# Second ranking through copies on ScalarE, weight fold spread over the first ranking, 528 tiles sorted instead of 512

## The chip, the cores and the metric

The program runs on one core of a Trainium2 chip. Five engines share it: TensorE (PE in the rows; PEld is its weight load), VectorE (DVE), ScalarE (ACT), GpSimd (POOL) and SyncE (SP, which only issues DMAs here). Each runs its own list of instructions in order, and semaphores tie them together. The metric is the device time of one execution in microseconds, the median of several runs.

## The reference

The input is a table of 6250 nodes with 256 features each, and 100,000 directed edges (src, dst). The output is computed in two steps, each added to its input.

```
h      = layernorm(x)
a_in   = mean over edges into a node of   (h @ W_in.T  + b_in )[src]
a_out  = mean over edges out of a node of (h @ W_out.T + b_out)[dst]
gi, gh = concat(a_in, a_out) @ W_ih.T + b_ih,   h @ W_hh.T + b_hh
x      = x + GRU gate(gi, gh, h)                  # reset, input and new gate
x      = x + mixture of experts(layernorm(x))     # 6 experts of 3 layers, the best 2 per node
```

The kernel folds W_in and W_out into W_ih (the weight fold): it averages rows of h itself and multiplies by the folded weights afterwards.

## The kernel before, in words

**Nodes and tiles.** Nodes are taken in 49 buckets of 128. Edges are taken in tiles of 128: 782 tiles hold the 100,000 edges, and NS = 784 columns are laid out for them, so that an array of one number per edge is 128 partitions by 784 columns. About 16 tiles of edges belong to one bucket.

**Two directions.** The mean over edges is made twice, once by dst (direction 0) and once by src (direction 1). For each, the edges have to be sorted by bucket. The sort has two parts.

*Ranking* gives each edge its place in the sorted list. `payloads`, `count_keys`, `slot_counts` and `slot_bases` count the edges of each bucket. Then `place_keys` goes over the NB = 50 buckets. For bucket b, DVE marks the edges of the bucket in `onehot` (128 x 784, f16; four buckets ahead, GROUP), PE makes the place that each edge would have (four matmuls into a pair of PSUM banks, two pairs taken in turn), and DVE merges the places of the marked edges into `position` with copy_predicated. A merge waits for its place (`place_summed`) and for itself (`merged`); the place two buckets on waits for the merge, which frees the banks. `slots_and_rows` splits a place into a slot and a row.

*Sorting* moves each edge's payload (its source node and the number within the bucket) to its place. In direction 0, 512 tiles (SORTED_TILES) go by matmul: for each tile DVE makes `row_word` and, for two tiles of a group of four, the slot steps; ACT makes the slot steps of the other two (`slot_steps`); PE multiplies them, four matmuls per tile, into four PSUM banks. Groups run in turns of four (`first_groups`, `first_columns`): FIRST_TURNS turns, and then ROW_TURNS = 3 turns after each of ten groups of rows of the layer norm. The other 272 columns go by POOL: one indirect DMA per column writes its 128 payloads into a list in HBM at `list_at`. When all have landed and the last part of the row table is stored, SP reads the list back (`raw_list`), and `decode_rows` on DVE adds it to what PE has summed. In direction 1 all 784 columns go by matmul.

**The fold.** `fold_weights` on PE makes 12 products in fp32 for each of two parts. Part 0 stands between places 24 and 25 of direction 0, part 1 behind the last place. ACT copies each part out of PSUM (`fold_done`). The sort in direction 0 comes behind part 1 on PE, and ACT's slot steps come behind its copies.

**Gathers and sums, direction 0.** After the decode POOL gathers, tile by tile, the row of each edge's source node from a table of split rows in HBM into a ring of 16 tiles in SBUF. A batch is four tiles. PE sums the rows of each bucket (`bucket_sum`): for each batch of the bucket a visit of eight matmuls with marks that DVE has made (`first_onehots`, `more_onehots`). The visits of a bucket but its last free ring slots (`slot_done`), for which POOL waits. DVE and ACT then make the mean (`mean_a`, `hi_mean_step`, `spill_mean`), and ACT issues its store.

Beside the sums of buckets 0 to 7, in `rank_bucket`, the ranking of direction 1 is done in chunks (COUNT_CHUNKS, PLACE_CHUNKS): DVE takes a chunk of places before the mean of the bucket before, and one behind the marks of the bucket's further visits; PE takes them before its visits and before the bucket's last visit. Bucket 2 has five places, buckets 3 to 7 nine each. ACT makes only the means there; behind the ranking (`ranked`) it issues the loads of the expert weights. From bucket 8 on the sorting of direction 1 stands beside the sums (`sort_bucket`: three groups of four tiles, the visits, two groups).

**After that** the gathers of direction 1 follow, with the gates and the routing beside them, and then the experts.

## Time and profile before

| what | value |
|---|---|
| time, median of 3 runs | 3040.43 us (3040.27 to 3041.02) |
| time of the profiled execution | 3047.64 us |
| its span, first to last instruction | 3045.6 us |
| TensorE matmul busy | 2501.0 us, 82% |
| GpSimd busy | 2136.2 us, 70% |
| VectorE busy | 1771.6 us, 58% |
| ScalarE busy | 1213.4 us, 40% |
| mean granted TensorE clock | 0.922 of 2.4 GHz |

All views are of one profiled execution, in microseconds from its first instruction. A busy share is an average over stages that have different limits, so the stages are read one by one: ranking of direction 0 up to 119 us, its sort up to 472, gathers of direction 0 from 503 to 1569, of direction 1 up to 2583, experts up to the end. The view of waits names, for the time that an engine stood idle, what ended it; "issue" is time in which it waited for nothing that the profile shows.

### The profile page before, as it was taken

What the parts mean: (1) busy time and instruction counts of PE and PEld (TensorE: products, weight loads), DVE (VectorE), ACT (ScalarE), POOL (GpSimd) and SP (SyncE); (2) the same over time, 40 slices, a digit from 0 to 9 for tenths busy, and PEclk for the clock granted to TensorE, in tenths of its full rate; (3) what the DMA queues carried; (4) which work ended last, traced back from release to release, by engine and by line L of the source; (5) the groups of instructions that cost most, each with busy time, mean ns of one, the idle gap of its engine ahead of it and who ended that gap; (6) DMA issues with size and microseconds to landing.
All of it is one profiled execution on the core that took longest, in us unless ns stands there. A gap on an engine that the chain in (4) does not pass through costs nothing. (4 is left out here: it accounts for less than half of the span.)

```text
span 3045.6 us, 60812 instructions
## 1 busy us (share of the span) xinstructions
PE 2501.0 (82%) x14509; PEld 1546.6 (51%) x14510; DVE 1771.6 (58%) x5419; ACT 1213.4 (40%) x1940; POOL 2136.2 (70%) x2101
## 2 busy tenths in 40 slices
PE   5899994667899998988958887888788887599895
PEld 2355552223445454544525555555555555377774
DVE  8877775765555555555635666667576766522221
ACT  6377770005666666666601111111111211044443
POOL 0377776765777777777777777777777777267875
PEclk9999997878999999999968999999899999599998
DMA  5011101335333333333334444444444444135553
GB/s 170 10 35 38 50 18 51 100 88 158 106 107 108 105 106 101 107 107 106 109 112 122 130 130 128 123 126 126 129 129 126 128 124 120 41 62 80 79 79 52
DMA packets 176190, 298.86 MB, mean 98 GB/s; under 512 B 49731, under 2 KB 121412, under 8 KB 176070
## 3 DMA queue, kind: packets, MB, share of 16 engines
q0 software_dynamic: 104512, 234.02, 29.6%
q10 hardware_dynamic: 49718, 41.41, 4.3%
q1 hardware_dynamic: 21840, 22.20, 2.3%
q14 instruction: 89, 0.73, 0.1%
q8 instruction: 31, 0.51, 0.1%
HBM read 255.56 MB, written 41.91 MB: 98 GB/s over the span
## 5 line engine op out<-in xcount | busy, mean ns | idle before, releaser
L441 POOL DMA_INDIRECT ring<-split_rows,live x782 | 784.5, 1003 | 289.1 <-issue 233.2
L441 POOL DMA_INDIRECT over<-split_rows,gather_row x782 | 774.8, 991 | 238.5 <-issue 231.3
L1640 PE MATMUL bank<-over,over 128*128 128x393 f16 x5184 | 897.8, 333 | 15.7 <-ACT over L615 15.7
L1640 PEld LDWEIGHTS bank<-over,over 128*128 128x128 f16 x5184 | 505.3, 99 | 385.0 <-ACT over L615 16.7
L615 ACT ACTIVATE over<-live,live 128x788 f16<-128x788 f16 x588 | 504.0, 938 | 258.4 <-PE bank L1640 175.5
L402 POOL DMA_INDIRECT list<-sort,sort x272 | 283.0, 1040 | 204.7 <-DVE sort L979 114.8
L1716 PE MATMUL bank<-over,dense 128*128 x976 | 290.9, 401 | 159.2 <-SPq L529 87.4
L1716 PE MATMUL bank<-ring,dense 128*128 x976 | 288.3, 403 | 115.0 <-SPq L529 70.3
L1717 PE MATMUL bank<-ones_col,dense 128*128 128x1 f16 x1952 | 331.8, 170 | 0.0
L995 DVE TENSOR_SCALAR over<-iota_cols,live,live 128x128 f32<-128x128 f16 x784 | 233.4, 350 | 139.6 <-PE bank L1640 139.4
L607 ACT ACTIVATE hi_mean<-bank,inv_count 128x256 f32<-128x256 f32 x98 | 46.5, 475 | 580.2 <-DVE inv_count L1118 323.7
L1716 PEld LDWEIGHTS bank<-over,dense 128*128 x976 | 98.7, 101 | 322.3 <-issue 241.1
L615 ACT ACTIVATE over<-live,sort 128x788 f16<-128x788 f16 x256 | 226.3, 942 | 69.7 <-PE bank L1640 68.3
L1716 PEld LDWEIGHTS bank<-ring,dense 128*128 x976 | 99.2, 102 | 265.7 <-issue 177.1
L1964 PE MATMUL bank<-over,over 128*128 128x256 f32 x864 | 207.2, 404 | 29.6 <-issue 29.2
L469 POOL DMA_INDIRECT out<-over,dense x108 | 175.0, 1620 | 76.6 <-issue 51.4
L1780 PE MATMUL bank<-dense,dense 128*128 128x256 f32 (+1 forms) x588 | 225.2, 383 | 0.0
L1094 DVE TENSOR_TENSOR dense<-live,node_key 128x512 f32 x244 | 169.0, 693 | 93.0 <-DVE dense L1121 37.7
L995 DVE TENSOR_SCALAR over<-iota_cols,sort,sort 128x128 f32<-128x128 f16 x512 | 163.1, 342 | 83.4 <-PE bank L1640 82.5
L1781 PE MATMUL bank<-w_gate_low,dense 128*128 128x256 f32 (+1 forms) x588 | 209.9, 357 | 0.0
L1782 PE MATMUL bank<-dense,dense 128*128 128x256 f32 (+1 forms) x588 | 207.3, 353 | 0.0
L1964 PEld LDWEIGHTS bank<-over,over 128*128 128x128 f32 x864 | 175.2, 204 | 59.5 <-issue 32.8
(305 smaller groups left out, 3518.7 us busy)
## 6 DMA issues: line engine op xcount, KB each, us to landing
norm<-in_x SPq DMA_DIRECT2D x20, 640.0 KB
ring<-split_rows,live POOLq DMA_INDIRECT x782
over<-split_rows,gather_row POOLq DMA_INDIRECT x782, 2.7
split_rows<-over SPq DMA_DIRECT2D x10, 640.0 KB, 3.4
dense<-in_x ACTq DMA_DIRECT2D x50, 128.0 KB, 2.2
dense<-in_edge_means ACTq DMA_DIRECT2D x50, 128.0 KB, 2.9
out<-dense ACTq DMA_DIRECT2D x25, 256.0 KB, 2.4
routed_rows<-dense ACTq DMA_DIRECT2D x25, 256.0 KB
```

What stands on the lines that cost most here:

```text
L402: g.indirect_dma_start(out=lists[0][:], out_offset=bass.IndirectOffsetOnAxis(ap=list_at[:, t_:t_ + 1], axis=0), in_=payload[:, 0, t_:t_ + ...
L441: g.indirect_dma_start(out=rings[d][:, i % ring_slots[d], :], out_offset=None, in_=table[:], in_offset=bass.IndirectOffsetOnAxis(ap=gather ...
L469: g.indirect_dma_start(out=out[:], out_offset=bass.IndirectOffsetOnAxis(ap=token[:, 2 * i + h:2 * i + h + 1], axis=0), in_=result[:, i % S ...
L615: a.activation(out_, iota_half, ACT.Sign, scale=-1.0, bias=slot_of[d][:, bass.ds(t, 1)]).then_inc(S["column_ready"], 1)
L995: ins = e.tensor_scalar(words, iota_cols[:, 0:P], row_of[d][:, bass.ds(t, 1)], pay_word[d][:, bass.ds(t, 1)], ALU.is_equal, ALU.mult)
L1640: ins = t.matmul(bank[h][:, 0:HS + 1], rows_(half), slots(h), start=False, stop=False, skip_group_check=True)
L1716: summed = t.matmul(sums[k][:, :], oh, rows, start=False, stop=False, skip_group_check=True)
L1717: ins = t.matmul(counts[k][:, 0:1], oh, ones_col[:], start=False, stop=False, skip_group_check=True)
L1780: t.matmul(o, a_hi, b_hi, start=first, stop=False, skip_group_check=True)
L1781: t.matmul(o, a_hi, b_lo, start=False, stop=False, skip_group_check=True)
L1782: return t.matmul(o, a_lo, b_hi, start=False, stop=last, skip_group_check=True)
L1964: ins = t.matmul(stream_bank[k][:, m * 2 * P:(m + 1) * 2 * P], w_stage[:, k, n_, c, m * P:m * P + P], right[:, k, c, :], start=(c == 0), s ...
```

## The change

It has four parts.

- **Fold.** `fold_weights` becomes `fold_product`, one product at a time. The places of direction 0 are made one by one, and behind those that FOLD_AFTER lists stands one product: part 0 behind places 1, 3, ... 23, part 1 behind places 28, 30, ... 44 and 45, 46, 47.
- **Sorted and scattered tiles.** SORTED_TILES becomes 528 (FIRST_TURNS 3), and the scatter goes up to TILES = 782 instead of NS = 784, so 254 columns are scattered. In direction 0 `slots_and_rows` makes the scattered columns first, with `list_at`, and then the sorted ones.
- **Places of direction 1.** ACT copies each place from PSUM into one of six buffers in SBUF (`copy_places`, COPIES), where slot steps and row words lie in other stages. DVE merges from the copy. The place two buckets on waits for ACT's copy (`place_copied`) instead of the merge, and a copy waits for the merge of six buckets before. Marks are made five buckets ahead (AHEAD) instead of four, in both directions.
- **Chunks.** PLACE_CHUNKS become ten chunks of five. On DVE both chunks of a bucket stand behind the marks of its further visits (`two_places`); PE keeps one before its visits and one before the last. Buckets 3 to 6 have ten places, buckets 2 and 7 five. On ACT the copies stand around the means. The clearing of the sort banks of direction 1 waits for the last copy instead of the last merge.

```diff
@@ -41,7 +41,7 @@
 KEY = 256
-SORTED_TILES = 512
+SORTED_TILES = 528
 TILES = -(-EDGES // P)
@@ -67,10 +67,13 @@
 CREDIT = 2
-FIRST_TURNS = 2
+FIRST_TURNS = 3
 ROW_TURNS = 3
+FOLD_AFTER = (tuple(range(1, 24, 2)), (*range(28, 45, 2), 45, 46, 47))
 COUNT_CHUNKS = ((0, 4), (4, 7), (7, 10), (10, 13))
-PLACE_CHUNKS = (0, 5, 10, 14, 19, 23, 28, 32, 37, 41, 46, 50)
+PLACE_CHUNKS = tuple(range(0, 51, 5))
+AHEAD = 5
+COPIES = 6
 SORT_BUCKET = 8
@@ -167,6 +170,9 @@
         onehot_at = SORT_BUFS // 2
+        place_copy = [over(region_at + 4 * (LIVE - sort_words) + 4 * k * NS if k < 4 else row_words_at + 4 * (k - 4) * NS,
+                           [2, HS]) for k in range(COPIES)]
+        assert 4 * NS <= onehot_at * STEPS // 2 and (COPIES - 4) * NS <= SORT_BUFS * P
         iota_half = carve("live", [STEPS], F16)
@@ -398,7 +404,7 @@
-            for t_ in range(SORTED_TILES, NS):
+            for t_ in range(SORTED_TILES, TILES):
@@ -517,7 +523,7 @@
-            sp.wait_ge(scatter_landed, (NS - SORTED_TILES) * 16)
+            sp.wait_ge(scatter_landed, (TILES - SORTED_TILES) * 16)
@@ -653,8 +659,22 @@
 
-            for j in range(SORT_BUCKET - 1):
-                spill_mean(j, j % 2)
+            def copy_places(n_):
+                for b in range(PLACE_CHUNKS[n_], PLACE_CHUNKS[n_ + 1]):
+                    act.wait_ge(S["place_summed"], NB + b + 1)
+                    if b >= COPIES:
+                        act.wait_ge(S["merged"], NB + 2 + b - COPIES + 1)
+                    a.copy(place_copy[b % COPIES], pairs[b % 2][:, :, 0:HS]).then_inc(S["place_copied"], 1)
+
+            spill_mean(0, 0)
+            spill_mean(1, 1)
+            copy_places(0)
+            for j in range(3, SORT_BUCKET - 1):
+                copy_places(2 * j - 5)
+                spill_mean(j - 1, (j - 1) % 2)
+                copy_places(2 * j - 4)
+            copy_places(9)
+            spill_mean(SORT_BUCKET - 2, SORT_BUCKET % 2)
             act.wait_ge(S["ranked"], 2)
@@ -959,28 +979,35 @@
                 e.tensor_copy(base_digits, s1).then_inc(S["base_ready"], 1)
-                for b in range(GROUP):
+                for b in range(AHEAD):
                     onehot(b, b, iota_bucket)
...
                 for b in range(first, last):
-                    if b + GROUP < NB:
-                        onehot(b + GROUP, (b + GROUP) % 8, iota_bucket)
-                    v.wait_ge(S["place_summed"], d * NB + b + 1)
+                    if b + AHEAD < NB:
+                        onehot(b + AHEAD, (b + AHEAD) % 8, iota_bucket)
+                    if d == 0:
+                        v.wait_ge(S["place_summed"], b + 1)
+                        places = pairs[b % 2][:, :, 0:HS]
+                    else:
+                        v.wait_ge(S["place_copied"], b + 1)
+                        places = place_copy[b % COPIES]
                     e.copy_predicated(two(position), two(slot_step[:, onehot_at + b % 8, 0:NS].bitcast(U16)),
-                                      pairs[b % 2][:, :, 0:HS]).then_inc(S["merged"], 1)
+                                      places).then_inc(S["merged"], 1)
                     v.wait_ge(S["merged"], d * NB + b + 3)
...
             def slots_and_rows(d):
-                step(e.tensor_copy(s0, position))
-                e.tensor_single_scalar(s1, s0, 7, ALU.arith_shift_right)
-                step(e.tensor_single_scalar(s2, s0, P - 1, ALU.bitwise_and))
-                if d == 0:
-                    e.scalar_tensor_tensor(out=list_at, in0=s2, scalar=float(2 * NS), in1=s1,
-                                           op0=ALU.mult, op1=ALU.add).then_inc(S["list_at_ready"], 1)
-                    v.wait_ge(S["list_at_ready"], 1)
-                e.tensor_copy(slot_of[d], s1)
-                step(e.tensor_copy(row_of[d], s2))
+                sorted_, scattered = (slice(0, NS if d else SORTED_TILES), slice(SORTED_TILES, TILES))
+                for cols in (sorted_,) if d else (scattered, sorted_):
+                    step(e.tensor_copy(s0[:, cols], position[:, cols]))
+                    e.tensor_single_scalar(s1[:, cols], s0[:, cols], 7, ALU.arith_shift_right)
+                    step(e.tensor_single_scalar(s2[:, cols], s0[:, cols], P - 1, ALU.bitwise_and))
+                    if cols is scattered:
+                        e.scalar_tensor_tensor(out=list_at[:, cols], in0=s2[:, cols], scalar=float(2 * NS),
+                                               in1=s1[:, cols], op0=ALU.mult, op1=ALU.add
+                                               ).then_inc(S["list_at_ready"], 1)
+                e.tensor_copy(slot_of[d][:, sorted_], s1[:, sorted_])
+                step(e.tensor_copy(row_of[d][:, sorted_], s2[:, sorted_]))
                 v.sem_inc(S["ranked"], 1)
@@ -1162,8 +1189,12 @@
 
+            def two_places(n_):
+                place_chunk(n_)
+                place_chunk(n_ + 1)
+
             def last_place():
-                place_chunk(10)
+                place_chunk(9)
                 slots_and_rows(1)
@@ -1171,8 +1202,8 @@
             for j in range(3, SORT_BUCKET - 1):
-                rank_bucket(j, lambda: place_chunk(2 * j - 5), lambda: place_chunk(2 * j - 4))
-            rank_bucket(SORT_BUCKET - 1, lambda: place_chunk(9), last_place)
+                rank_bucket(j, lambda: None, lambda: two_places(2 * j - 5))
+            rank_bucket(SORT_BUCKET - 1, lambda: None, last_place)
             for part in range(3):
@@ -1573,19 +1604,24 @@
             pe.sem_inc(S["list_used"], 1)
-            def fold_weights(n_):
+            def fold_product(n_, m):
                 bc = b_conv[:].rearrange("p (a c m) -> p a c m", a=2, c=2)
                 lo_, hi_ = ((0, 2 * D), (2 * D, G3))[n_]
-                for i in range(4):
-                    t.matmul(banks[7][0:2, 0:hi_ - lo_], bc[:, i // 2, i % 2, :], w_ih_raw[:, i, lo_:hi_],
-                             start=(i == 0), stop=(i == 3))
-                for c in range(2):
-                    for o, first, last in ((banks[4 + c][:, 0:2 * D], 0, 2 * D),
-                                           (banks[6][:, c * D:c * D + D], 2 * D, G3)):
-                        for k in range(2):
-                            ins = t.matmul(o, w_conv[:, 2 * n_ + k, c * P:c * P + P],
-                                           w_ih_raw[:, 2 * n_ + k, first:last], start=(k == 0), stop=(k == 1))
-                ins.then_inc(S["fold_summed"], 1)
+                if m == 0 and n_ == 0:
+                    pe.wait_ge(S["fold_in"], 11 * 16)
+                if m == 0 and n_ == 1:
+                    pe.wait_ge(S["fold_done"], 1)
+                if m < 4:
+                    t.matmul(banks[7][0:2, 0:hi_ - lo_], bc[:, m // 2, m % 2, :], w_ih_raw[:, m, lo_:hi_],
+                             start=(m == 0), stop=(m == 3))
+                    return
+                c, part, k = (m - 4) // 4, (m - 4) // 2 % 2, m % 2
+                o, first, last = ((banks[4 + c][:, 0:2 * D], 0, 2 * D),
+                                  (banks[6][:, c * D:c * D + D], 2 * D, G3))[part]
+                ins = t.matmul(o, w_conv[:, 2 * n_ + k, c * P:c * P + P],
+                               w_ih_raw[:, 2 * n_ + k, first:last], start=(k == 0), stop=(k == 1))
+                if m == 11:
+                    ins.then_inc(S["fold_summed"], 1)
 
@@ -1613,7 +1649,10 @@
                     pe.wait_ge(S["onehot_ready"], d * 2 * NB + NB + b + 1)
-                    pe.wait_ge(S["merged"], d * NB + b + 1)
+                    if d == 0:
+                        pe.wait_ge(S["merged"], b + 1)
+                    elif b >= 2:
+                        pe.wait_ge(S["place_copied"], b - 1)
                     for h in range(2):
@@ -1627,12 +1666,11 @@
             pe.wait_ge(S["spread_ready"], 4)
-            place_keys(0, 0, NB // 2)
-            pe.wait_ge(S["fold_in"], 11 * 16)
-            fold_weights(0)
-            place_keys(0, NB // 2, NB)
-            pe.wait_ge(S["fold_done"], 1)
-            fold_weights(1)
+            for b in range(NB):
+                place_keys(0, b, b + 1)
+                for n_ in range(2):
+                    if b in FOLD_AFTER[n_]:
+                        fold_product(n_, FOLD_AFTER[n_].index(b))
 
@@ -1752,9 +1790,10 @@
             rank_bucket(2, lambda: slot_prefix(1), first_place)
-            for j in range(3, SORT_BUCKET):
+            for j in range(3, SORT_BUCKET - 1):
                 rank_bucket(j, lambda: place_chunk(2 * j - 5), lambda: place_chunk(2 * j - 4))
-            pe.wait_ge(S["merged"], 2 * NB + 2)
+            rank_bucket(SORT_BUCKET - 1, lambda: place_chunk(9), None)
+            pe.wait_ge(S["place_copied"], NB)
             clear_sort()
```

## Rows read from the trace of the kernel before

**Rows 1.** Page, costliest groups on POOL: count | busy, mean ns | idle before, releaser.

```profile
L441 POOL DMA_INDIRECT ring<-split_rows,live x782 | 784.5, 1003 | 289.1 <-issue 233.2
...
L402 POOL DMA_INDIRECT list<-sort,sort x272 | 283.0, 1040 | 204.7 <-DVE sort L979 114.8
```

**Rows 2.** Waits of POOL in 500:760, 760:1569, 1569:2600: us, times, longest.

```profile
POOL ring L441 <- PE bank L1716: 41.2, 8, 17.7
...
POOL ring L441 <- PE bank L1716: 7.2, 8, 1.3
...
POOL over L441 <- PE bank L1716: 6.7, 22, 0.3
```

**Rows 3.** Timeline, last scatter to first gather: start, us, engine, line [idle before].

```profile
494.45 0.96 POOL L402 DMA_INDIRECT list<-sort,sort  x1 [0.30 <-issue]
496.60 0.33 SPq L521 DMA_DIRECT2D sort<-list  x1
499.91 0.26 DVE L1034 TENSOR_SCALAR live<-bank 128x96 f32<-128x96 f32 x1 [27.22 <-DMA sort<-list]
...
502.94 0.98 POOL L441 DMA_INDIRECT ring<-split_rows,live  x1 [7.53 <-DVE live L1048]
```

**Rows 4.** Timeline, sort of direction 0: first and last work of PE and DVE.

```profile
123.34 0.47 DVE L995 TENSOR_SCALAR over<-iota_cols,sort,sort 128x128 f32<-128x128 f16 x1 [0.58 <-DVE sort L983]
...
127.79 343.82 PE L1640 MATMUL bank<-over,over 128*128 128x393 f16 x2044 [1.45 <-ACT over L615]
...
462.95 1.49 DVE L894 TENSOR_TENSOR over<-over,over 128x1280 f16<-128x1280 f32 x1
...
472.45 0.24 DVE L1021 TENSOR_SCALAR live<-iota_cols,first_place 50x128 f16<-50x128 f16 x1
```

**Rows 5.** Timeline of DVE, bucket 3 to bucket 4 in the second ranking.

```profile
576.34 0.30 DVE L1085 TENSOR_SCALAR node_key<-iota_cols,bucket_key 128x128 f32<-128x128 f16 x1 [1.40 <-issue]
...
594.41 1.03 DVE L970 COPY_PREDICATED sort<-over,bank 128x784 f32<-128x784 uint16 x1 [3.71 <-PE bank L1621]
...
601.22 0.29 DVE L1085 TENSOR_SCALAR node_key<-iota_cols,bucket_key 128x128 f32<-128x128 f16 x1 [1.40 <-issue]
```

**Rows 6.** Timeline around the fold's first part, in the first ranking.

```profile
79.64 5.43 PE L1586 MATMUL bank<-ring 128*128 128x512 f32 x16
...
85.58 0.57 ACT L601 COPY w_gate<-bank 128x512 f32<-128x512 f32 x1
...
85.77 1.03 DVE L970 COPY_PREDICATED sort<-over,bank 128x784 f32<-128x784 uint16 x1 [7.29 <-PE bank L1621]
```

**Rows 7.** Timeline, last five merges of the first ranking to the first scatter.

```profile
113.70 5.29 DVE L970 COPY_PREDICATED sort<-over,bank 128x784 f32<-128x784 uint16 x5
...
119.03 0.57 DVE L975 CAST sort<-sort 128x784 int32<-128x784 f32 x1
...
120.71 0.98 DVE L979 SCALAR_TENSOR_TENSOR sort<-sort,sort 128x784 int32<-128x784 int32 x1
...
122.56 1.24 POOL L402 DMA_INDIRECT list<-sort,sort  x1 [114.84 <-DVE sort L979]
```

**Rows 8.** Windows: us, busy of PE, PEld, DVE, ACT, POOL, PE clock, DMA.

```profile
34.00:42.00 8.00, 0.44 (x4) 0.32 (x5) 7.12 (x24) 6.95 (x32) 0.00 (x0) 0.68 0.33 98
42.00:47.00 5.00, 5.00 (x16) 1.78 (x14) 4.50 (x8) 4.94 (x23) 0.00 (x0) 0.50 0.48 128
...
575.00:676.00 101.00, 66.89 (x320) 25.78 (x320) 67.53 (x112) 1.90 (x4) 64.39 (x66) 0.78 0.31 90
```

**Rows 9.** Page, DMA issues: count, KB each, us from issue to landing.

```profile
split_rows<-over SPq DMA_DIRECT2D x10, 640.0 KB, 3.4
```

**Rows 10.** Timeline, end of the second ranking to POOL's next gather.

```profile
694.05 4.23 DVE L970 COPY_PREDICATED sort<-over,bank 128x784 f32<-128x784 uint16 x4 [3.77 <-PE bank L1621]
...
702.33 9.72 ACTq L662 DMA_DIRECT2D dense<-in_e_w  x3
...
724.39 0.95 POOL L441 DMA_INDIRECT ring<-split_rows,live  x1 [17.66 <-PE bank L1716]
```

More of the change, by code:

```diff
@@ L309, in gnn_moe_program @@
                  "dve_step onehot_ready onehot_used slots16_ready slot_prefix_ready base_ready "
-                 "list_at_ready list_zeroed list_in  merged place_summed ranked sort_ready sort_used column_ready half_ready receivers_ready "
+                 "list_at_ready list_zeroed list_in  merged place_summed place_copied ranked sort_ready sort_used column_ready half_ready receivers_ready "
                  "decoded  turn owners_marked owners_summed rows_landed slot_done "
```

## The prediction

> **What bounds the kernel now.** I read the waits of GpSimd (POOL) first, as POOL has the longest single job: one indirect DMA for each of 782 tiles of gathered rows, in two directions. A gather takes 1.003 us plus an issue gap of about 0.3 us (233.2 / 782) [rows 1], and in the first direction POOL waits for TensorE (which must free ring slots) 41.2 us in total before 760 us, then only 7.2 us up to 1569 us and 6.7 us in the whole second direction [rows 2]. So behind those waits POOL is the bound, and whatever makes it leave the last of them earlier by x makes the end come earlier by x. Two things stand ahead of that, and the reader is to see both: the first gather starts only at 502.94 [rows 3], and then come the 41.2 us, 17.7 of them in one piece.
>
> The first gather waits for the edge list, which has two makers. POOL scatters 272 tiles one by one; the last goes out at 494.45, SyncE reads the list back at 496.60, and VectorE (DVE) goes on at 499.91, after 27.22 us with nothing to do [rows 3]. TensorE sorts the other 512 tiles and is busy without a break from 127.79 to 471.61 [rows 4]; DVE's last work beside it ends at 472.69. The scatters are 27 us late against the sort: this is the first wait that the change touches.
>
> In the ranking of the second direction (buckets 2 to 7, to 698 us) the loop on DVE needs 24.88 us for a bucket [rows 5], where POOL needs 16 gathers, 16 x 1.30 = 20.8 us. POOL is ahead there and waits.
>
> **The change, part by part.** Sums are made inside the profiled execution: 3047.64 us, its span 3045.6. The median shown, 3040.43, is 7.2 us less; I take the gain of the sum off the median unchanged.
>
> *Fold behind single places.* Today twelve fp32 products of the weight fold stand in one block in the middle of the first ranking, and the merge after it comes 7.29 us late [rows 6]. The twelve others come after the last place, and the sort cannot start before them and before ScalarE's (ACT's) copies of them. In the new order one product follows every second place. The merges go at (113.70 - 85.77) / 20 = 1.396 us each (20 lie between the two rows) [rows 6, 7]; of that TensorE uses about 0.67 us for a place, four matmuls as for a tile of the sort (343.82 / 511) [rows 4]. The second part of the block, four products of 512 columns and four of 256, takes 5.43 us [rows 6], so 0.9 for a wide one, and two places and a product are 2.2 us in 2.8. So the 7.29 us go. The cover is thin in two places. At the start TensorE runs at 1.2 GHz, clock 0.50 in 42 to 47 us, with 16 matmuls in 5.00 us [rows 8]: a place lasts 1.25 us and a wide product 1.8, and the one behind place 1 makes the third merge wait about 1.3 us. At the end products 9 to 11 stand behind places whose merges go at 1.06 us: 0.1 us. Bounds: nothing lost to 2.5 us. The last merge then ends at 118.99 - 7.29 + 1.4 = 113.1.
>
> *Slots and rows.* Now six operations of 784 columns, from 119.03 to 122.76 [rows 4, 7] (DVE then waits 0.58 us up to its first sort operation at 123.34). New: four on 254 columns, five on 528, 22% fewer columns and three starts more. I take 3.4 us (ends 2.9 and 4.2): sort data is ready at 116.5. The list addresses are the first four, about 1.3 us instead of 2.66 (ends 0.9 and 2.7), so the first scatter goes at about 115.3 instead of 122.56, as POOL follows 0.87 us behind.
>
> *Where the sort starts.* Today the matmuls flow only from 127.79 [rows 4], behind the second fold and ACT's copies; one tile done before counts, so the flow starts at 127.1 in effect. New: 0.58 us from rows ready to DVE's first operation as today, 0.75 us for its tile, 117.8. That is 9.3 us earlier.
>
> *528 and 254 tiles.* 16 tiles more at 0.673 us are 10.8 us, so the sort ends at 471.6 - 9.3 + 10.8 = 473.1. DVE's tail stays 1.1 us behind it: 474.2. The scatters lose 18 x 1.372 = 24.7 us ((494.45 - 122.56) / 271) and start 7.3 us earlier: the last at 462.4, its list readable 5.46 us later by today's rows. But SyncE has the last table store in front of the readback: DVE's low half now ends at 464.44, is stored about 3.4 us later and read back in another 3.3 [rows 3, 4, 9], which moves with the sort to 472.7. That still is 1.5 us before DVE. So what is late next is the sort, not the scatters: decode at 474.2 instead of 499.91, **25.7 us** earlier. I take 25 for part of a possible slow start (below); bounds 20 to 27.
>
> *Second ranking through ACT.* ACT copies each place out of PSUM into one of six buffers, and DVE merges from there. TensorE then waits for ACT's copy of two places before, not for the merge, so its five places ahead of a bucket's sums no longer pace DVE. Today a bucket's 24.88 us are 9 merges x 1.396 = 12.56, a wait for TensorE of 3.71, and 8.61 of key, marks and mean [rows 5]. New: 10 merges in buckets 3 to 6, 13.96 + 8.61 = 22.57, the wait gone. Bucket 7 has five merges left, without marks, at 1.06 us: 7.2 (8.61 without the gap ahead of the key) + 5.3 = 12.5. From 576.34 on that is 4 x 22.57 + 12.5 = 102.8 against 694.05 + 4.23 - 576.34 = 121.9 today [rows 5, 10]: 19.1 less. Against it: the first place passes through ACT, 0.9 us; and where TensorE is at half clock (mean 0.78 here [rows 8]) its visits and ten places take nearly the cycle, 0.5 us for each of four buckets. The copy has no row; the nearest is ACT's copy of 512 columns from PSUM, 0.57 us [rows 6], so 0.57 to 0.87 for 784, under the 1.396 of a merge: hidden. ACT is nearly idle there, 1.90 of 101 us [rows 8]; behind the copies in its order stand the bucket means, for which DVE waits, but a bucket's first five places are copied while DVE still merges, about 2 us before the mean. If that cover goes, see the last rival. The merge from SBUF has no row either: between 0.57, if it ran like the cast of 784 columns, and the 1.02 of today; the nearest is the three-operand operation in SBUF, 0.98 [rows 7]. I take 0.98, 1.8 us less over 45 merges. Sum 19.1 - 0.9 - 2.0 + 1.8 = **18 us**; bounds 5 and 26.
>
> By the Trainium skill, VectorE: DVE Perf Modes, rules for kernel authors, one either accepts the slow rate from PSUM or copies to SBUF first if many operations follow; here one follows each copy, so by the rule the copy pays nothing in DVE's own time, and the 0.98 beside 1.02 agrees. What it would make of the whole is the first rival.
>
> *From the last merge on nothing changes.* From 698.28 the chain runs over slots and rows, ACT's 9.72 us of issuing weight loads, three groups of sorting and the first visit of bucket 8, and POOL goes on at 724.39, 26.1 us later [rows 10]. POOL's own work up to there is 724.39 - 502.94 - 41.2 = 180.2 us, and the new chain leaves it 221.5 - 18 = 203: it still waits some 23 us, so the whole 18 arrive.
>
> Sum: 25 + 18 = 43, some of it rounded down; 3040.4 - 43 = **2997 us**.
>
> **The rivals.** *The copies only add a stage.* For: TensorE, ACT and DVE become three in a row, and the wait of 3.71 us could be one for marks or rows that stays. Against: the five places ahead depend on marks already made. Then the ranking gives nothing: 3040.4 - 25 = 3015.
>
> *TensorE starts the sort at half clock.* For: it was idle before 42 us (0.44 us busy in 8) and then ran 5.0 us at 0.50 [rows 8]; the new sort follows about 3.7 us without work, which the fold fills today. Against: clearing matmuls stand in between. Five us at half speed cost 2.5 us, all on the path, as the sort ends last: 25.7 - 2.5, 2999 us. By the Trainium skill, TensorE: Matmul & The Clock Gate, Part 1, an idle TensorE is throttled until activity releases it; the rows around 42 us agree.
>
> *Merges from SBUF at double rate.* 0.57 instead of 0.98 takes 18 us off DVE; but then POOL's 20.8 us per bucket bounds it, 1.8 us x 4 and 2 in bucket 7 further: about 2988. Against: it has three operands in fp32, and the row with such operands shows 0.98.
>
> *ACT's order closes a loop (slower).* DVE's mean needs ACT's mean, which stands behind five copies, which need TensorE's five places, behind the last visit and the five places before. If none of it overlaps DVE's merges, the loop at half clock is 2 x 5 x 1.25 + 0.9 (the last copy) = 13.4 us more in each of five buckets: 67 - 43 = 24 slower, 3064. It decides from 43 / 5 = 8.6 us of wait per mean on. For: the order in ACT's program is fixed. Against: the marks for those places are made up to 14 us ahead of the mean.
>
> **How the numbers follow.** Forecast 0.61, around 2997 (own range 2990 to 3005); copies only add 0.13; half clock 0.14; double rate 0.08; closed loop 0.04. The range goes from 2986 (double rate, no loss at the start) to 3015 (no gain in the ranking); left out are the closed loop and the tails of the others, up to 0.2. Below 0.2%, 6 us, a measurement of this kernel can't tell a change. All but the closed loop are faster: 0.95; same 0.01, slower 0.04.
>
> **What would show it.** The twelve-product block's gap of 7.29 is gone and merges before 113 us have no idle time over 1.5 us; matmuls of the sort flow from about 118 us and end near 473; POOL's last scatter goes before 465 and DVE no longer waits for the list but for the sort; decode starts at 474 +- 3. In the ranking the key of a bucket comes every 22 to 23 us, the merges take 0.98, copies under 0.9; POOL's long wait ends about 680. The prediction is wrong if decode starts after 480, if the keys stay 25 us apart, or if POOL shows new waits after 700 us.

## The result and the profile after

The changed kernel takes 2996.76 us, the median of 2995.95 to 2999.83, against 3040.72 us before (3040.27 to 3041.26): a ratio of 0.9857, 95% interval 0.984 to 0.9874, or 44.0 us less. The profiled execution took 2996.77 us. The forecast was 2997.

The first rows are the page's costliest groups on POOL (count | busy us, mean ns | idle us before, what ended it), the next its waits from 460 to 760 us (total, times, longest).

```profile
L447 POOL DMA_INDIRECT ring<-split_rows,live x782 | 793.9, 1015 | 265.3 <-issue 233.4
...
L408 POOL DMA_INDIRECT list<-sort,sort x254 | 267.8, 1054 | 188.8 <-DVE sort L1006 106.3
```

```profile
POOL ring L447 <- PE bank L1754: 13.6, 3, 13.0
```

Against [rows 1] POOL stands 24 us less idle before its gathers, but each gather is 12 ns longer; against [rows 2] 41.2 us of waits for ring slots have become 13.6. Both are taken up below.

The timeline of the changed kernel, first ranking to first gather (start, us, engine, line, [idle before]):

```profile
45.71 1.04 DVE L995 COPY_PREDICATED sort<-over,bank 128x784 f32<-128x784 uint16 x1 [0.62 <-PE bank L1660]
...
113.74 1.31 POOL L408 DMA_INDIRECT list<-sort,sort  x1 [106.29 <-DVE sort L1006]
...
116.16 19.10 PE L1678 MATMUL bank<-over,over 128*128 128x393 f16 x103 [3.72 <-DVE over L1025]
...
439.73 33.28 PE L1678 MATMUL bank<-over,over 128*128 128x393 f16 x197
...
462.90 1.13 POOL L408 DMA_INDIRECT list<-sort,sort  x1 [0.30 <-issue]
...
469.27 0.33 SPq L527 DMA_DIRECT2D sort<-list  x1
...
473.95 0.26 DVE L1061 TENSOR_SCALAR live<-bank 128x96 f32<-128x96 f32 x1 [0.22 <-DVE live L1048]
...
476.98 0.98 POOL L447 DMA_INDIRECT ring<-split_rows,live  x1 [12.95 <-DVE live L1075]
```

The 27.22 us in front of the decode [rows 3] are 0.22 us, and they are DVE's own: the list is read back under the end of the sort. The sort's last matmul ends at 473.01, and DVE's work beside it ends last. Decode starts at 473.95 instead of 499.91. TensorE's sort follows 3.72 us without work, and the windows show what that costs (length, busy us and count on PE, PEld, DVE, ACT, POOL, then the granted clock):

```profile
116.00:118.00 2.00, 1.84 (x6) 0.89 (x7) 2.00 (x9) 2.00 (x4) 1.61 (x2) 0.50 0.05 8
118.00:120.00 2.00, 2.00 (x9) 0.98 (x8) 2.00 (x9) 2.00 (x3) 1.48 (x2) 0.62 0.01 0
120.00:124.00 4.00, 4.00 (x25) 2.31 (x24) 4.00 (x15) 4.00 (x6) 3.39 (x3) 1.00 0.02 0
```

At clock 1.00 there are 25 matmuls in 4 us, ahead of that 15. So the start at half clock, one of the rivals, did happen.

Next the second ranking, DVE and POOL in bucket 3, and then its end:

```profile
574.82 0.29 DVE L1112 TENSOR_SCALAR node_key<-iota_cols,bucket_key 128x128 f32<-128x128 f16 x1 [1.40 <-issue]
...
583.33 1.03 DVE L995 COPY_PREDICATED sort<-over,over 128x784 f32<-128x784 uint16 x1
584.05 1.09 POOL L447 DMA_INDIRECT ring<-split_rows,live  x1 [0.30 <-issue]
584.73 1.03 DVE L995 COPY_PREDICATED sort<-over,over 128x784 f32<-128x784 uint16 x1
585.45 1.10 POOL L447 DMA_INDIRECT ring<-split_rows,live  x1 [0.30 <-issue]
586.14 1.03 DVE L995 COPY_PREDICATED sort<-over,over 128x784 f32<-128x784 uint16 x1
586.85 1.11 POOL L447 DMA_INDIRECT ring<-split_rows,live  x1 [0.30 <-issue]
...
597.01 0.29 DVE L1112 TENSOR_SCALAR node_key<-iota_cols,bucket_key 128x128 f32<-128x128 f16 x1 [1.39 <-issue]
...
648.41 5.32 DVE L995 COPY_PREDICATED sort<-over,over 128x784 f32<-128x784 uint16 x5
...
657.90 10.01 ACTq L682 DMA_DIRECT2D dense<-in_e_w  x3
...
668.28 7.69 ACT L621 ACTIVATE over<-live,live 128x788 f16<-128x788 f16 x9 [24.22 <-issue]
...
680.51 1.25 POOL L447 DMA_INDIRECT ring<-split_rows,live  x1 [13.00 <-PE bank L1754]
```

A bucket takes 22.2 us instead of 24.88 [rows 5], and no merge in it waits for TensorE. POOL resumes (makes its next gather behind the long wait at the end of the ranking) at 680.51, 43.9 us before the 724.39 of [rows 10], which is about the gain of the medians. The spans of the two profiled executions differ by 50.6 us; the 6.7 us beyond lie behind 680 us and are about the 7.2 us by which the execution profiled before stood above its median.

### The profile page after: what moved, and what is told of

The parts are those of the page before. It is cut to its first block and busy times, and to the rows that moved or that the text cites. A ratio compares the mean times of both kernels' runs of the same rounds, so it can differ in the third digit from the quotient of the medians.

```text
span 2995.0 us, 61130 instructions
## 1 busy us (share of the span) xinstructions
PE 2501.6 (84%) x14573; PEld 1553.9 (52%) x14574; DVE 1777.3 (59%) x5446; ACT 1259.9 (42%) x1998; POOL 2125.4 (71%) x2083
## 5 line engine op out<-in xcount | busy, mean ns | idle before, releaser
L447 POOL DMA_INDIRECT ring<-split_rows,live x782 | 793.9, 1015 | 265.3 <-issue 233.4
L1678 PEld LDWEIGHTS bank<-over,over 128*128 128x128 f16 x5248 | 510.6, 98 | 389.3 <-ACT over L621 14.4
L408 POOL DMA_INDIRECT list<-sort,sort x254 | 267.8, 1054 | 188.8 <-DVE sort L1006 106.3
L621 ACT ACTIVATE over<-live,sort 128x788 f16<-128x788 f16 x264 | 233.7, 942 | 79.9 <-PE bank L1678 73.6
L2003 PE MATMUL bank<-over,over 128*128 128x256 f32 x864 | 207.3, 404 | 29.1 <-issue 27.4
```

The source lines that it names most:

```text
L408: g.indirect_dma_start(out=lists[0][:], out_offset=bass.IndirectOffsetOnAxis(ap=list_at[:, t_:t_ + 1], axis=0), in_=payload[:, 0, t_:t_ + ...
L447: g.indirect_dma_start(out=rings[d][:, i % ring_slots[d], :], out_offset=None, in_=table[:], in_offset=bass.IndirectOffsetOnAxis(ap=gather ...
L621: a.activation(out_, iota_half, ACT.Sign, scale=-1.0, bias=slot_of[d][:, bass.ds(t, 1)]).then_inc(S["column_ready"], 1)
L1678: ins = t.matmul(bank[h][:, 0:HS + 1], rows_(half), slots(h), start=False, stop=False, skip_group_check=True)
L2003: ins = t.matmul(stream_bank[k][:, m * 2 * P:(m + 1) * 2 * P], w_stage[:, k, n_, c, m * P:m * P + P], right[:, k, c, :], start=(c == 0), s ...
```

## The experiments

Each time is the median of four executions unless said otherwise. They ran in four groups, each on a chip of its own with the kernel before beside it as a neighbour, which gave 3041.74, 3042.40, 3040.62 and 3038.10 us; the ratios are to the neighbour.

**The parts alone.** The first kernel takes back the second ranking, the second takes back all else.

```diff
-PLACE_CHUNKS = tuple(range(0, 51, 5))
-AHEAD = 5
+PLACE_CHUNKS = (0, 5, 10, 14, 19, 23, 28, 32, 37, 41, 46, 50)
+AHEAD = 4
...
-                        v.wait_ge(S["place_copied"], b + 1)
-                        places = place_copy[b % COPIES]
+                    v.wait_ge(S["place_summed"], d * NB + b + 1)
+                    places = pairs[b % 2][:, :, 0:HS]
```

> Only the first part of the change (spread fold, 528 sorted and 254 scattered tiles, slots and rows in two ranges); the second ranking merges from PSUM in the chunks of before. Theory (the two parts stand in line ahead of POOL's gathers and add up): decode starts at about 474 as after the change, POOL's wait for ring slots stays near 41 us, and the time is 3040.7 - 26 = 3015 us (3012 to 3018). Rival (the first part's gain is partly eaten by the ranking, since gathers start earlier but the ranking beside them doesn't): under 20 us of gain, 3021 or more. Rival (the first part carries nearly all): 3000 or less.

```diff
-SORTED_TILES = 528
-FIRST_TURNS = 3
+SORTED_TILES = 512
+FIRST_TURNS = 2
...
-            for b in range(NB):
-                place_keys(0, b, b + 1)
+            place_keys(0, 0, NB // 2)
...
```

> Only the second part (copies on ACT, the new chunks, marks five ahead); 512 and 272 tiles, fold in two blocks, slots and rows as before. Theory (parts add up): decode at about 500, key to key 22.3 us instead of 24.9, POOL's wait for ring slots 13 us instead of 41, time 3040.7 - 18 = 3022.7 us (3020 to 3026). Rival (the second part only uses a lead that the first part gives, so alone it is worth less): 3028 or more. If both kernels' gains sum to less than 40 us, the parts don't simply add.

First part alone: 3016.86 us, ratio 0.9921 (0.9904 to 0.9938). Second part alone: 3025.71 us, ratio 0.9948 (0.9932 to 0.9965). Of the first, DVE's wait for the sixth place of bucket 3, and POOL's waits from 460 to 760 us:

```profile
594.50 1.03 DVE L977 COPY_PREDICATED sort<-over,bank 128x784 f32<-128x784 uint16 x1 [4.52 <-PE bank L1639]
```

```profile
POOL ring L447 <- PE bank L1733: 43.2, 8, 20.0
```

The old wait of 3.71 us [rows 5] is back, at 4.52 (from 3.08 to 4.93 in the five buckets), and so are POOL's 41 us. The two gains are 24.9 and 16.0 us, together 40.9. To see whether both at once give more than that, the changed kernel ran again:

> The changed kernel again, on the chip of the runs beside it. Both theories of the spread of its parts (their gains add up, or the first part alone plus the second alone give less than both) need its gain from one chip: 43 to 44 us below the kernel before if it repeats, 41 or less if the single parts, 24.9 and 16.0, are the whole of it.

2995.85 us, ratio 0.9858 (0.9841 to 0.9874), 44.8 us below its neighbour. The parts add up but for 3 to 4 us; this run was on another chip than the two parts. The traces put these in the ranking: from decode to POOL's resuming the kernel before needs 224.5 us, the first part alone 226.8, the second alone 207.8, both 206.6. Behind an earlier start the old ranking is 2.3 us slower, the new one isn't. That is one execution of each, and the spread of the times is of that size, so more isn't read from it.

**The balance of sort and scatters.**

```diff
-SORTED_TILES = 528
+SORTED_TILES = 512
...
```

> The changed kernel with 512 tiles sorted and 270 scattered. Theory (with 528 the sort ends last, with 512 the scatters do): the sort ends 10.8 us earlier, but 16 more scatters of 1.33 us end about 21 us later, so the list is read back late and DVE waits for it: decode at about 488, 14 us after the changed kernel's 474, time 2996.8 + 14 = 3011 us (3007 to 3014). Rival (528 or 512 is no matter, the spread fold alone carries the first part): within 3 us of 2997. Rival (the sort alone paces, fewer tiles are better): 2986.

```diff
-SORTED_TILES = 528
+SORTED_TILES = 544
...
```

> The changed kernel with 544 tiles sorted and 238 scattered: the other side of the balance. Theory (with 528 the sort ends last, 1.5 us behind the list): 16 tiles more cost their 0.673 us each, decode at 484.7 instead of 474, 2996 + 10.8 = 3007 us (3004 to 3009), with DVE waiting for the sort, not for the list. Rival (the list and its readback end last at 528 too): fewer scatters help, decode no later than 476, 2997 or less.

With 512 tiles 3009.79 us, ratio 0.9897 (0.9881 to 0.9914); with 544 tiles 3002.46 us, ratio 0.9882 (0.9863 to 0.9900). Decode in each:

```profile
490.06 0.26 DVE L1061 TENSOR_SCALAR live<-bank 128x96 f32<-128x96 f32 x1 [24.66 <-DMA sort<-list]
```

```profile
483.99 0.26 DVE L1061 TENSOR_SCALAR live<-bank 128x96 f32<-128x96 f32 x1 [0.22 <-DVE live L1048]
```

With 512 DVE waits 24.66 us for the list; with 544 it waits for no list, and decode is 10.0 us late. So 528 lies between, and there the sort ends last, as worked out. Counted from the last merge of the first ranking, which leaves out how early an execution ranks, decode moves by 14.4 and 10.6 us. Against their neighbours the two kernels give back 12 to 13 and 8 to 9 of the changed kernel's 44 to 45 us, and 3002.46 lies below the 3004 to 3009 that I had expected. That this is some 2 us less than decode moves is not explained, and where the executions of one kernel spread over 6 to 7 us it may be chance.

**The fold in blocks again.**

```diff
-            for b in range(NB):
-                place_keys(0, b, b + 1)
...
+            place_keys(0, 0, NB // 2)
+            for m in range(12):
+                fold_product(0, m)
+            place_keys(0, NB // 2, NB)
+            for m in range(12):
+                fold_product(1, m)
```

> The changed kernel with the fold again in two blocks of twelve products, behind place 24 and behind the last place. Theory (both blocks stand on the path: about 6 us in the first ranking, and TensorE's block and ACT's copies behind it hold up the start of the sort): the matmuls of the sort flow from about 127 instead of 117.8, decode at 483 to 484 instead of 474, time 2996.8 + 9.5 = 3006 us (3004 to 3009). Rival (only the block inside the ranking costs, the second one is hidden): 6 us more, 3003. Rival (spreading moves nothing, the scatters paced the first part): within 2 us of 2997.

3002.30 us, ratio 0.9872 (0.9856 to 0.9889): 5.5 us more than the changed kernel, 4.6 to 5.3 against the neighbours. That is below the 3004 to 3009 expected, and near the 3003 of the rival that only the block inside the ranking costs. Decode starts at 481.56, 7.6 later.

```profile
84.45 1.03 DVE L995 COPY_PREDICATED sort<-over,bank 128x784 f32<-128x784 uint16 x1 [7.29 <-PE bank L1660]
...
123.88 0.83 PE L1679 MATMUL bank<-over,over 128*128 128x393 f16 x4
```

The 7.29 us of [rows 6] are back to the hundredth, and the sort starts 7.7 us later than at 116.16. The trace answers the rival: the last merge ends at 117.69 instead of 111.55, which is the first block's 6.1 us, and from there to decode 363.9 us go by instead of 362.4, so the second block costs 1.5 us more. I had expected 9.5 in all: the block in front of the sort keeps TensorE busy, its clock is 1.00 there, and the 1.6 us of a slow start (measured below) fall away. So both blocks were on the path, but the second one also kept TensorE's clock up.

**Copies and order, each without the other.** One kernel keeps the new order on DVE and merges from PSUM; the other keeps the copies and DVE's old order.

```diff
-                        places = place_copy[b % COPIES]
+                    places = pairs[b % 2][:, :, 0:HS]
...
-                    elif b >= 2:
-                        pe.wait_ge(S["place_copied"], b - 1)
+                    pe.wait_ge(S["merged"], d * NB + b + 1)
...
```

> The changed kernel without the copies: DVE merges from PSUM again and TensorE's place two buckets on waits for the merge, but the ten chunks, DVE's order (both chunks behind the marks) and the marks five ahead stay. Theory (the copies are needed, as TensorE's five places ahead of the visits otherwise wait for DVE, which waits for the visits): key to key 25 us or more, POOL's wait near 41 us again, time 3012 us or more. Rival (the new order on DVE does it, the copies are a by-stage): key to key 22.3 us, 2997 +- 3. On the gathers: if the merges from SBUF slow POOL's gathers down (1.055 us each beside the ranking against 0.995 before), these are back at 0.99 to 1.00 here; if it is the denser ranking, they stay above 1.03.

```diff
-                rank_bucket(j, lambda: None, lambda: two_places(2 * j - 5))
-            rank_bucket(SORT_BUCKET - 1, lambda: None, last_place)
+                rank_bucket(j, lambda: place_chunk(2 * j - 5), lambda: place_chunk(2 * j - 4))
+            rank_bucket(SORT_BUCKET - 1, lambda: place_chunk(9), last_place)
```

> The changed kernel with the copies, but with DVE's old order: one chunk of places ahead of a bucket's mean, one behind the marks of its visits. Theory (copies and order go together: with the old order DVE still stands ahead of the mean with a chunk whose places TensorE makes behind marks and sums, so some of the wait of 3.7 us per bucket stays, and the copy pays a part): key to key 23.5 us, time 3003 us (2999 to 3010). Rival (the copies alone do it, the order is no matter): 22.3 us and 2997. Rival (the copies alone give nothing): 24.8 us and 3016. On the gathers: merges from SBUF as in the changed kernel, so if these slow POOL, a gather beside the ranking stays at 1.05 us.

Order alone: 3020.84 us, ratio 0.9927 (0.991 to 0.9944). Copies alone: 3017.37 us, ratio 0.9915 (0.9897 to 0.9932). Neither is better than the first part with no new ranking at all (3016.86), and both need more than the changed kernel's 22.2 us for a bucket of ten places, 28.2 and 27.4. DVE in the second half of a bucket's places with the order alone; then with the copies alone, with TensorE ahead of it:

```profile
599.62 1.03 DVE L977 COPY_PREDICATED sort<-over,bank 128x784 f32<-128x784 uint16 x1 [6.07 <-PE bank L1639]
```

```profile
592.46 0.61 PE L1753 MATMUL bank<-ring,dense 128*128 x1 [9.10 <-DVE dense L1121]
...
599.36 1.04 DVE L995 COPY_PREDICATED sort<-over,over 128x784 f32<-128x784 uint16 x1 [4.96 <-ACT over L667]
```

With the order alone TensorE can't make its five places ahead of the visits, as each but two needs a merge that DVE does only behind the marks; the visits come late, the second five places later still, and DVE waits 6.07 us. With the copies alone TensorE makes the five early, but DVE merges them ahead of the mean and the marks; TensorE stands 9.10 us without work, then does the visits at half clock (0.59 us a matmul against 0.38), and DVE waits 4.96 us for the place behind them. Together the copies let TensorE go ahead, and the five merges in hand cover its visits. My estimate for the copies alone, 23.5 us a bucket and 3003 us, was wrong, and so was the picture of a part that each half would bring; the rival's 3016 came. The chunks of five and the marks five ahead stay in both kernels, so their own share is not separated.

**What slows the gathers.** From the first gathers of the ranking to its last merge, POOL's groups of lines in the kernel before, the changed one, order alone and copies alone (columns as on the page):

```profile
L441 POOL DMA_INDIRECT ring<-split_rows,live x129 | 128.6, 997 | 60.7 <-issue 37.2 <-PE bank L1716 23.5
```

```profile
L447 POOL DMA_INDIRECT ring<-split_rows,live x120 | 127.7, 1064 | 36.6 <-issue 36.3 <-PE bank L1754 0.3
```

```profile
L447 POOL DMA_INDIRECT ring<-split_rows,live x115 | 115.6, 1005 | 67.1 <-PE bank L1733 33.6 <-issue 33.5
```

```profile
L447 POOL DMA_INDIRECT ring<-split_rows,live x116 | 123.4, 1064 | 55.2 <-issue 34.1 <-PE bank L1753 21.1
```

The two with merges from SBUF show 1.064 us, the two with merges from PSUM 0.997 and 1.005, and the pace of the ranking is not what sorts them. Merges and copies come together in this, so a last kernel takes the one with the order alone and lets ACT copy each place behind its merge from PSUM, for no reader:

```diff
+            def copy_places(n_):
+                for b in range(PLACE_CHUNKS[n_], PLACE_CHUNKS[n_ + 1]):
+                    act.wait_ge(S["merged"], NB + 2 + b + 1)
...
+                    a.copy(place_copy[b % COPIES], pairs[b % 2][:, :, 0:HS]).then_inc(S["place_copied"], 1)
...
```

> The kernel with the new order but merges from PSUM, and beside them ACT copies each place to SBUF behind its merge, for no reader. Its time says nothing of the change (a merge, a copy and TensorE's next place but one stand in one line); it is made for the mean time of a gather beside the ranking. Theory (merges that read SBUF slow POOL's gathers, 1.064 us with them in three kernels, 0.997 to 1.005 without in three others): ACT's copies are no cause, a gather takes 0.99 to 1.01 us here. Rival (ACT's writes to SBUF do it): 1.04 us or more.

One execution, 3030.71 us.

```profile
L447 POOL DMA_INDIRECT ring<-split_rows,live x134 | 132.1, 986 | 98.8 <-PE bank L1750 60.4 <-issue 38.4
...
L667 ACT COPY over<-bank 128x784 f32<-128x784 f32 x50 | 40.6, 812 | 98.7 <-DVE sort L991 98.7
```

With all 50 copies a gather takes 0.986 us. ACT's writes are no cause; what is left are the merges that read SBUF. How they slow a gather is read from the traces in the last section.

**What was still on the path.** Two more edits go beyond the change. POOL still waits 13.00 us at the end of the ranking, under ACT's 10.01 us of issuing loads, so these were spread; and the bank clearing was repeated to fill TensorE's gap ahead of the sort.

```diff
+            for n_ in range(TURN):
+                bucket_columns(0, n_)
+                if n_ < 3:
+                    load_experts(n_)
...
```

> The changed kernel, but ACT issues the three big loads of expert weights one by one behind the slot steps of buckets 8, 9 and 10 instead of all ahead of the first slot steps. Theory (from the last merge on the chain runs through ACT's 10.0 us of issuing loads, and POOL still waits 13.0 us for its end): the first slot steps come about 10 us earlier, POOL's long wait shrinks from 13.0 to about 3 and it resumes at 670 instead of 680, time 2996.8 - 10 = 2987 us (2984 to 2990). Rival (the three loads, 3.3 us of ACT each, then hold up the slot steps of buckets 8 to 10, for which POOL waits just as long): within 3 us of 2997. Rival (POOL is already bound by its own gathers, the wait left is no path): no change.

```diff
...
-            clear_sort()
+            for _ in range(6):
+                clear_sort()
```

> The changed kernel with the loads spread (as in the run of that alone) and with the clearing of the sort banks issued six times instead of once ahead of the first sort, so that TensorE has work in the 3.7 us before the sort's first tile. Theory (TensorE stood idle there and starts the sort at a granted clock of 0.50, which costs 10 tiles x 0.168 = 1.7 us on the path): the sort's matmuls flow at 1.00 from the first tile, decode 1.7 us earlier than the changed kernel's, time 1.7 us below the kernel with the loads spread alone, near 2985 us. Rival (the clock falls whatever stands there, or falls later): decode within 0.5 us of the changed kernel's. Rival (the extra clearing is itself late): decode later by 1 us or more.

Loads spread: 2991.77 us, ratio 0.9825 (0.9805 to 0.9844). Both: 2986.19 us, ratio 0.9806 (0.9787 to 0.9825). The timeline of the first, and windows of the second at the sort's start:

```profile
662.09 10.39 PE L1684 MATMUL bank<-over,over 128*128 128x393 f16 x48 [5.56 <-DVE over L1028]
...
673.93 0.94 POOL L447 DMA_INDIRECT ring<-split_rows,live  x1 [5.76 <-PE bank L1760]
```

```profile
116.00:118.00 2.00, 1.62 (x11) 0.75 (x10) 1.42 (x6) 1.03 (x2) 1.68 (x2) 1.00 0.01 0
118.00:120.00 2.00, 2.00 (x14) 1.16 (x13) 2.00 (x9) 2.00 (x3) 1.42 (x2) 1.00 0.01 0
```

The loads gave 5 to 7 us, not 10. Decode to POOL's resuming takes 199.2 us instead of 206.6, 7.4 less: ACT's first slot steps come 10 us earlier, but DVE's row words are late next (5.56 us of TensorE's wait). And POOL waits 1.4 and 3.0 us anew, at 716 and 740 us. With the clearing the clock is 1.00 from the first tile, and from the last merge to decode 360.8 us go by instead of 362.4: 1.6 us, as expected from the rows. A last version keeps the clearing and hands the loads to SyncE instead:

```diff
+                marks = (0, *(LOADS_AFTER if d == 0 else ()), whole)
+                for n, (first, last) in enumerate(zip(marks, marks[1:])):
...
+                    if last < whole:
+                        sp.wait_ge(S["ranked"], 2)
+                        name = ("e_w1", "e_w2", "e_w3")[n]
...
```

> The changed kernel with the sort banks cleared six times ahead of the first sort, and the three big loads of expert weights issued by SyncE, behind batches 40, 48 and 56 of the gathers' landings, instead of by ACT. Theory (in the kernel with loads spread on ACT the waits of 3 us that remained between buckets came from ACT's issuing between slot steps; SyncE has nothing to do there but hand on landings, of which the ring covers 16 tiles): POOL's wait at the end of the ranking near 3.7 us as with the loads spread, no later wait over 1 us up to 760, time 2983 us (2980 to 2987), 13 below the changed kernel. Rival (a load holds SyncE up for 3.3 us, TensorE gets its rows later and POOL's ring slots come free later): three new waits of POOL of 2 to 3 us, 2990. Rival (POOL's own gathers bind there already): as the kernel with both edits on ACT, 2986.

2985.77 us, ratio 0.9821 (0.9805 to 0.9838). Its longest wait for ring slots in 460 to 760 us:

```profile
669.78 0.96 POOL L448 DMA_INDIRECT ring<-split_rows,live  x1 [4.03 <-PE bank L1760]
```

The later waits of 3 us are gone, but the time is that of the version before within what can be told. Both lie some 11 us below the changed kernel.

## Why the prediction was right, and where it wasn't

**The whole.** 25 + 18 us were forecast. By the traces decode came 26.0 us earlier, of which 1.2 belong to the execution (its first merge is at 42.19 against 43.39, and kernels with the same code up to there show 41.8 to 43.6), and decode to POOL's resuming shrank by 17.9. The places of both gains are those named, and both stand behind experiments that take them back one by one. Several terms inside were off and partly cancelled, so that the total came within 1 us of the forecast is in part luck.

**First part.** The third merge waits 0.62 us, not 1.3, and the last merge ends at 111.55 instead of the forecast 113.1; 1.2 us of that are the execution's. Slots and rows take 3.3 us against 3.4, and the list is readable at about 472.6 (469.27 and 3.3) against 472.7. The sort at full clock from the start was the step that failed: it starts at 0.50, which costs 1.6 us by the run that fills the gap. It was a rival with a chance of 0.14 and a price of 2.5 us, and 0.7 us of it were in the forecast's 25. "Clearing matmuls stand in between" did not help: four of them lie at the front of the gap, not in it. The sort ends at 473.01, as forecast (473.1), only because it also starts 1.6 us earlier than the 117.8 worked out. Making the scattered columns first was not taken back by itself; in the traces the first scatter follows the last merge by 2.2 us instead of 3.6.

**Second part.** ACT's copies in the changed kernel; its windows from bucket 3's ranking to the last merge (columns as above); and the first place of the ranking, in the changed kernel and in the kernel before:

```profile
L667 ACT COPY over<-bank 128x784 f32<-128x784 f32 x50 | 38.9, 814 | 56.8 <-PE bank L1660 56.8
```

```profile
552.00:653.00 101.00, 71.48 (x369) 29.02 (x367) 81.83 (x135) 34.53 (x47) 78.88 (x73) 0.80 0.35 102
```

```profile
544.41 1.04 DVE L995 COPY_PREDICATED sort<-over,over 128x784 f32<-128x784 uint16 x1 [5.22 <-ACT over L667]
```

```profile
568.14 1.03 DVE L970 COPY_PREDICATED sort<-over,bank 128x784 f32<-128x784 uint16 x1 [3.12 <-PE bank L1621]
```

The copy takes 0.81 us, within 0.57 to 0.87, hidden; DVE's wait per bucket is gone. Four terms missed. The merge from SBUF was put at 0.98 us after a three-operand row of [rows 7] (whose operands are int32, not fp32 as the rival on the double rate has it); it is 1.033, and from PSUM 1.022 to 1.027, so 1.8 us of gain were 0.5 of loss. The 2.0 us for TensorE at half clock did not come: its mean clock in 552 to 653 us is 0.80, hardly over the 0.78 of [rows 8], but from bucket 3 on no merge waits; the five merges in hand cover it. The first place's wait grew by 2.1 us, from 3.12 to 5.22, not by 0.9; but the first part alone, without copies, has 4.66 there, so about 0.6 is the copy's. The rest came with TensorE's clock: ahead of that place all twelve matmuls on gathered rows take 0.59 to 0.61 us in both kernels, where in the kernel before the last six take 0.38 to 0.40. And what a bucket takes beside merges is 8.2 us, not 8.61, some 2 us over five buckets.

**Behind the ranking.** That POOL would still wait was right, that it would be 23 us was not: it is 13.0. The failed step is "POOL's own work is 180.2 us": by the same sum it is 189.9 (680.51 - 476.98 - 13.6), and 120 gathers at 1.064 instead of 0.997 are 8.0 us of the difference. With another 13 us off the chain this would have been the bound.

**Rivals.** The copies alone do only add a stage (3017); with the order they don't. The closed loop did not appear, in buckets 3 and 4 the mean waits 0.62 us for ACT's. Merges at double rate fell with 1.033.

## What to carry over

When three engines pass work round in a ring, a buffer and the order that uses it pay together: here each alone was worth nothing behind the first part, and both 20 us. Work spread out of a block may take with it what kept TensorE's clock up, so look at what then lies right ahead of the next long run of matmuls. And price an operand's move from PSUM to SBUF also by who else uses SBUF at that time.

## What the runs showed of the hardware

POOL's gathers fell into step with DVE: in the timeline of bucket 3 gathers start at 584.05, 585.45 and 586.85, merges at 583.33, 584.73 and 586.14, both every 1.40 us, where before a gather went every 1.30 on average. The starts and ends in the traces show how. In the changed kernel 47 gathers start while a merge runs and take 1.14 us on average; those that start while DVE is idle take 0.945. What is added follows from how much of the merge is left: nothing with 0.15 us left, 0.16 with 0.32, 0.75 with 0.91. Where more than 0.2 us is left it is the rest of the merge less 0.16 us, to within 0.01. So a gather that starts beside a merge from SBUF goes on only when the merge has ended. In the kernel before, 32 gathers start beside a merge from PSUM and take 0.95 us, whether 0.1 or 0.98 us of it is left. But of 13 that start beside the making of marks (L1094, which reads two arrays from SBUF) 11 take longer, up to 1.27 us, by the rest of it less 0.13 us.

In step, a gather starts when 0.32 us of a merge is left, so each pays 0.16. Sixteen gathers in step need 22.4 us, as long as the bucket's 22.2: POOL has no slack left in the ranking, and its waits for ring slots there are 0.3 us. What a faster merge would bring was not run.

By the Trainium skill, SBUF — State Buffer, section SBUF: two separate sides, VectorE and GpSimd take turns at one pair of SBUF ports: where a VectorE operation has two inputs in SBUF and a GpSimd operation reads SBUF, whichever of the two starts first takes the pair for its whole length, and the other waits. The new merge has two such inputs, mask and place, and the old one took the place from PSUM; a gather reads its row numbers from SBUF. The gathers agree, in kind and in size. That the merge waits too is not seen: 47 of the 50 merges start while a gather runs, and they take 1.03 us like the other three.
